# An adaLN-style attention and MoE block: mixing matrices loaded block by block, the scale row from a broadcast column, a key buffer zeroed by GpSimd, x loaded a group per iteration

### What is the reference?

```python
def cond(x, subjects, weights):
    return jnp.einsum('bct,bcd->bdt', x, weights[subjects])

def bitlinear(x, w):                      # per token: layernorm, quantise to 8 bits; ternary weights
    x_norm = subln(x)
    return jnp.einsum('bsd,od->bso', activation_quant(x_norm), weight_quant(w))

def attn(x, wq, wk, wv, wp):              # 16 heads of 16, causal, softmax
    q, k, v = (bitlinear(x, w) for w in (wq, wk, wv))
    ...
    return bitlinear(out, wp)

def ffn(x, router_w, gate_w, up_w, down_w):   # 16 experts, best 2 per token, F = 96
    ...

x = x + attn(cond(x, itok_B_0_7, L0_cond_weights), wq, wk, wv, wp)
x = x + ffn(cond(x, itok_B_1_198, L0_cond2_weights), router_w, gate_w, up_w, down_w)
```

### What does the change do?

The masked copies of GpSimd go: `bd1` and `bd2` are zeroed once, and for each group four DMAs per matrix put the 32x32 blocks on the diagonal straight from DRAM. `diag` goes: TensorE multiplies the scale column, broadcast to 128 columns, by the identity, tile by tile. kx[1] is zeroed by a GpSimd memset instead of two DMAs, vx by ScalarE instead of GpSimd. x is loaded one group per iteration instead of six groups in a row. The weights lie at first in x's later tiles, the gathered rows in qT, and the copy of the transposed weights moves behind the first centring. GpSimd issues the gathers earlier in its start-up.

```diff
-    mix_rows = [arena[:, KX_WORDS:KX_WORDS + 1024], arena[:, KX_WORDS + 1024:KX_WORDS + 2048]]
-    mix = [sb(f"mix{i}", [P, TILES + TG, SEQ]) for i in range(2)]
     bd1 = [sb(f"bd1_{i}", [P, TG, BT, SEQ]) for i in range(2)]
     bd2 = [sb(f"bd2_{i}", [P, TG, BT, SEQ]) for i in range(2)]
-    w_nat = arena[:, KX_WORDS + 2048:KX_WORDS + 4096].rearrange("p (w o d) -> p w o d", w=4, o=KC)
-    w_z = arena[:, KX_WORDS + 4096:KX_WORDS + 6144].rearrange("p (w o d) -> p w o d", w=4, o=KC)
-    w_q = arena[:, KX_WORDS + 6144:KX_WORDS + 7168].bitcast(bf16).rearrange("p (w o d) -> p w o d", w=4, o=KC)
+    w_nat = X[:, 16:24, :].rearrange("p (w o) d -> p w o d", w=4)
+    w_z = X[:, 24:32, :].rearrange("p (w o) d -> p w o d", w=4)
+    w_q = X[:, 12:16, :].rearrange("p t d -> p (t d)").bitcast(bf16).rearrange("p (w o d) -> p w o d", w=4, o=KC)
...
+    mix_rows = [qT[i][:, :, :].rearrange("p c t -> p (c t)") for i in range(2)]
...
-            def regroup(i, t0, t1, part):
-                put = mix_d[i][t0 * BT:t1 * BT, :]
-                sp.dma_start(put, mix_rows[i][t0 * BT:t1 * BT, :]).then_inc(mix_put[part], 16)
-                if part < 2:
-                    load_x(part)
-                sp.wait_ge(mix_put[part], 16)
-                sp.dma_start(mix[i][:, t0:t1, :], put.rearrange("b (c d) -> (b c) d", d=SEQ).rearrange("(t p) d -> p t d", p=P)).then_inc(mix_in[part], 16)
-
+            def load_bd(dst, i, g, done):
+
+                rows = mix_d[i].rearrange("(t b) (c d) -> b c t d", b=BT, d=SEQ)
+                for b in range(BT):
+                    sp.dma_start(dst[b * SEQ:(b + 1) * SEQ, :, b, :], rows[b][:, g * TG:(g + 1) * TG, :]).then_inc(done, 16)
+
+            def load_bd1(g):
+                if absent(g):
+                    return
+                wait(sp, y_ready, g, 2, 2, lag=2)
+                load_bd(bd1[g % 2], 0, g, bd1_in[g % 2])
+
+            def load_bd2(g):
+                if absent(g):
+                    return
+                if g == 0:
+                    sp.wait_ge(mix_put[2], 16)
+                    sp.wait_ge(bdz_ok, 2)
+                wait(sp, hT_ready, g, 2, 2, lag=2)
+                wait(sp, h_ready, g, 2, 2, lag=2)
+                load_bd(bd2[g % 2], 1, g, bd2_in[g % 2])
+
+            def next_x(g):
+                if absent(g):
+                    return
+                if g == 3:
+                    sp.wait_ge(wT_ps, 1)
+                sp.wait_ge(x_in[g % 2], (g // 2) * 16)
+                load_x(g)
+
+            def put_mix(i, t0, t1, part):
+                sp.dma_start(mix_d[i][t0 * BT:t1 * BT, :], mix_rows[i][t0 * BT:t1 * BT, :]).then_inc(mix_put[part], 16)
+
+            load_x(0)
             sp.wait_ge(mix_got[0], 16)
-            sp.wait_ge(mixz_ok, 1)
-            regroup(0, 0, TG, 0)
-            regroup(0, TG, TILES, 1)
+            put_mix(0, 0, TG, 0)
+            put_mix(0, TG, TILES, 1)
+            sp.wait_ge(bdz_ok, 1)
+            sp.wait_ge(mix_put[0], 16)
+            load_bd1(0)
+            load_x(1)
+            sp.wait_ge(mix_put[1], 16)
+            load_bd1(1)
             sp.wait_ge(mix_got[1], 16)
-            regroup(1, 0, TILES, 2)
+            put_mix(1, 0, TILES, 2)
             sp.dma_start(rw[:, :, :], w_router.rearrange("(c p) e -> p c e", p=P)).then_inc(rw_in, 16)
...
-                    sp.wait_ge((zero0_ok, zero1_ok)[g], (1, 16 * KC)[g])
+                    sp.wait_ge((zero0_ok, zero1_ok)[g], 1)
                 for h in range(HC):
                     rows = slice(h * HD, (h + 1) * HD)
                     sp.dma_start(kx[g % 2][rows, :, h, :], kT[rows, :, :]).then_inc(kx_in, 16)
 
-            def zero_kx1():
-                sp.wait_ge(wT_ps, 1)
-                sp.wait_ge(const_ok, 1)
-                zeros = pT[1][:, :, :].rearrange("p c i -> p (c i)")
-                for c in range(KC):
-                    sp.dma_start(kx[1][:, c, :, :], zeros.unsqueeze(1).to_broadcast([P, HC, GT])).then_inc(zero1_ok, 16)
...
             def iteration(it):
                 put_v(it - 1)
                 spread_v(it - 1)
+                load_bd1(it + 2)
+                load_bd2(it - 1)
                 spread_k(it)
-                if it == 0:
-                    zero_kx1()
-
-            for g in range(2, GROUPS):
-                sp.wait_ge(x_in[g % 2], (g // 2) * 16)
-                load_x(g)
+                next_x(it + 2)
...
+            for i in range(2):
+                last = g_.memset(bd1[i][:, :, :, :], 0.0)
+            last.then_inc(bdz_ok, 1)
+            for t_, v_ in ((ident, 0.0), (ones, 1.0), (ones_b, 1.0), (before, 1.0), (seen, 1.0), (own, 1.0), (half, -0.5)):
+                g_.memset(t_[tuple([slice(None)] * len(t_.shape))], v_)
+            pool.wait_ge(ids_in, 32)
+            for i, table in enumerate((w_mix1, w_mix2)):
+                g_.indirect_dma_start(mix_rows[i], None, table.rearrange("s c d -> s (c d)"),
+                                      bass.IndirectOffsetOnAxis(ap=ids[:, i:i + 1], axis=0)).then_inc(mix_got[i], 16)
+            pool.drain()
...
-            g_.memset(mix[0][:, :, :], 0.0).then_inc(mixz_ok, 1)
-            g_.memset(v_sb[:, :, :, :], 1.0)
-            g_.memset(vx[:, :, :, :], 0.0)
-            pool.wait_ge(mix_in[0], 16)
-
-            def spread(dst, i, g):
-
-                src = mix[i][:, bass.ds(g * TG, TG), :].unsqueeze(2).to_broadcast([P, TG, BT, SEQ])
-                return g_.tensor_tensor(dst[:, :, :, :], src, own[:, :].unsqueeze(1).unsqueeze(3).to_broadcast([P, TG, BT, SEQ]), ALU.mult)
-
-            def spread1(g):
-                if absent(g):
-                    return
-                if g == 1:
-                    pool.wait_ge(mix_in[1], 16)
-                wait(pool, y_ready, g, 2, 2, lag=2)
-                spread(bd1[g % 2], 0, g).then_inc(bd1_ok, 1)
-
-            def spread2(g):
-                if absent(g):
-                    return
-                if g == 0:
-                    pool.wait_ge(mix_in[2], 16)
-                wait(pool, hT_ready, g, 2, 2, lag=2)
-                wait(pool, h_ready, g, 2, 2, lag=2)
-                spread(bd2[g % 2], 1, g).then_inc(bd2_ok, 1)
+
+            def zero_kx1():
+
+                pool.wait_ge(z1_ok, 1)
+                g_.memset(kx[1][:, :, :, :], 0.0).then_inc(zero1_ok, 1)
...
-            def diag_(g):
-                if absent(g):
-                    return
-                wait(pool, s1_ok, g, 1, 1)
-                wait(pool, srow_ready, g, 1, 1, lag=1)
-                g_.tensor_tensor(diag[:, :, :], ident[:, :].unsqueeze(1).to_broadcast([P, TG, P]),
-                                 s1[:, :].unsqueeze(2).to_broadcast([P, TG, P]), ALU.mult).then_inc(diag_ok, 1)
...
-                diag_(it)
                 if it == 0:
-                    spread1(1)
+                    zero_kx1()
                 sub_max(it - 1, 0)
                 rstd_o(it - 2)
-                spread1(it + 2)
                 scatter(it - 4, 3)
                 sub_max(it - 1, 1)
                 sub_max(it - 1, 2)
-                spread2(it - 2)
...
+            a_.memzero(vx[:, :, :, :]).then_inc(vxz_ok, 1)
+
+            def copy_w():
+
+                act.wait_ge(wT_ps, 1)
+                for i in range(2):
+                    a_.activation(wT[:, 2 * i:2 * i + 2, :, :], ps_s[i][:, :].bitcast(bf16).rearrange("p (w c o) -> p w c o", w=2, c=KC), ACT.Copy).then_inc(wT_ok, 1)
...
+                if g < 2:
+                    act.wait_ge(mix_put[g + 1], 16)
...
+                if it == 0:
+                    copy_w()
...
-                    wait(pe, bd1_ok, g, 1, 1)
+                    pe.wait_ge(bd1_in[g % 2], 16 * BT * (g // 2 + 1))
...
-                wait(pe, diag_ok, g, 1, 1)
+                wait(pe, s1_ok, g, 1, 1)
                 wait(pe, srow_copied, g, 1, 1, lag=1)
                 wait(pe, h_copied, g, 2, 2, lag=3)
-                t_.matmul(ps_a[:, :], ones[:, :], diag[:, :, :].rearrange("p t q -> p (t q)"), start=True, stop=True).then_inc(srow_ready, 1)
+                for t in range(TG):
+                    last = t_.matmul(ps_a[:, t * P:(t + 1) * P], s1[:, t:t + 1].to_broadcast([P, P]), ident[:, :], start=True, stop=True)
+                last.then_inc(srow_ready, 1)
...
-                    wait(pe, bd2_ok, g, 1, 1)
+                    pe.wait_ge(bd2_in[g % 2], 16 * BT * (g // 2 + 1))
```

More of the change, by code:

```diff
@@ L129, in build_in @@
     s_p = sb("s_p", [P, TG])
-    diag = sb("diag", [P, TG, P])
     xq = sb("xq", [P, KC, GT], bf16)
@@ L195, in build_in @@
     ids_in, w_in, rw_in = sem("ids_in"), sem("w_in"), sem("rw_in")
-    mix_got, mix_put, mix_in = [[sem(f"{n}{i}") for i in range(m)] for n, m in (("mix_got", 2), ("mix_put", 3), ("mix_in", 3))]
+    mix_got, mix_put, bd1_in, bd2_in = [[sem(f"{n}{i}") for i in range(m)] for n, m in (("mix_got", 2), ("mix_put", 3), ("bd1_in", 2), ("bd2_in", 2))]
     x_in = [sem("x_in0"), sem("x_in1")]
```

(44 more changed lines are left out.)

### What does the profiler show before the change?

One profiled execution on the slowest core, in us unless ns is written; L12 is line 12 of the kernel. 1 busy time (PEld: TensorE's weight loads), 2 busy tenths in 40 slices (PEclk: granted clock), 3 DMA queues, 4 the chain that ended last, 5 costly groups with the idle time before them and its releaser, 6 DMA issues.

```text
span 466.7 us, 10912 instructions
## 1 busy us (share of the span) xinstructions
PE 323.6 (69%) x3195; PEld 244.4 (52%) x3209; DVE 279.8 (60%) x913; ACT 245.3 (53%) x579; POOL 254.4 (55%) x270
## 2 busy tenths in 40 slices
PE   0334747998988979898888540699799979980000
PEld 0222324675747647574656430598688968970000
DVE  2855228789899898989887746244334424441531
ACT  7233246878767876877786330366566646650000
POOL 8421211614765656575667856076656646675572
PEclk9958859999999999999999575699999989995555
DMA  5888974150534427072565676466646645616993
GB/s 181 222 186 222 308 140 108 29 115 1 143 93 97 115 49 187 23 173 63 139 163 162 179 198 255 125 171 174 176 135 177 174 133 160 173 32 210 349 387 133
DMA packets 77999, 73.05 MB, mean 157 GB/s; under 512 B 40058, under 2 KB 65023, under 8 KB 77824
## 3 DMA queue, kind: packets, MB, share of 16 engines
q1 hardware_dynamic: 66304, 48.22, 41.7%
q0 software_dynamic: 7296, 20.02, 11.9%
q10 hardware_dynamic: 4352, 4.20, 2.6%
HBM read 35.36 MB, written 30.62 MB: 141 GB/s over the span
## 4 chain that ended last, share of the span: by engine, by line
PE 24%; DVE 23%; DMA 16%; DVEq 12%; issue 12%; POOL 8%; SPq 3%; ACT 1%; POOLq 0%; ACTq 0%
PE bank L1347 8%; PE bank L1358 5%; DMA arena<-y_d 4%; DMA v_d<-v_sb 3%; POOL y_d L542 3%; PE bank L1340 3%; DMA mix_d<-arena 3%; DVEq L884 2%; DVE stats L892 2%; DMA X<-in_x 2%; DVEq L844 2%; DVE amax L845 2%; POOL arena L549 2%; DVE cen L885 2%; PE bank L1249 2%
## 5 line engine op out<-in xcount | busy, mean ns | idle before, releaser
L542 POOL DMA_INDIRECT y_d<-cen,di x79 | 77.7, 984 | 55.2 <-issue 32.0
L497 POOL DMA_INDIRECT routed<-hrow,posi x64 | 63.1, 985 | 20.1 <-issue 16.9
L1051 DVE SCALAR_TENSOR_TENSOR kT<-kT,hrow,bank 128x96 f32<-128x96 f32 x79 | 24.8, 314 | 79.3 <-ACT kT L737 78.5
L486 POOL TENSOR_TENSOR sc<-sc,mx 128x512 f32<-128x512 f32 x32 | 33.6, 1049 | 61.2 <-DVE mx L874 61.0
L1347 PE MATMUL bank<-arena,qT 128*128 x316 | 66.5, 334 | 0.0
L1347 PEld LDWEIGHTS bank<-arena,qT 128*128 128x128 f32 x316 | 51.2, 196 | 0.5 <-issue 0.4
L1340 PE MATMUL bank<-ident,hrow 128*128 128x128 f32 x158 | 31.5, 283 | 25.9 <-DMA hrow<-routed 20.0
L1358 PE MATMUL bank<-arena,sc 96*128 x158 | 47.9, 386 | 0.1
L732 ACT ACTIVATE qT<-bank 128x256 f32<-128x256 f32 x79 | 30.0, 380 | 26.3 <-PE bank L1340 26.1
L742 ACT ACTIVATE cen<-bank 128x256 f32<-128x256 f32 x79 | 30.3, 383 | 25.1 <-PE bank L1358 23.5
L1340 PEld LDWEIGHTS bank<-ident,hrow 128*128 128x128 f32 x158 | 22.5, 146 | 34.8 <-DMA hrow<-routed 20.4
(11 more groups left out here) (170 smaller groups left out, 774.0 us busy)
## 6 DMA issues: line engine op xcount, KB each, us to landing
hrow<-routed SPq DMA_DIRECT2D x79, 129.0 KB, 2.3
arena<-y_d SPq DMA_DIRECT2D x16, 512.0 KB, 5.4
v_d<-v_sb SPq DMA_DIRECT2D x8, 544.0 KB, 4.2
vx<-v_d SPq DMA_DIRECT2D x32, 136.0 KB
X<-in_x SPq DMA_DIRECT2D x8, 512.0 KB, 4.7
arena<-kT SPq DMA_DIRECT2D x64, 64.0 KB
arena<-pT SPq DMA_DIRECT2D x2, 2048.0 KB, 12.6
out_x<-X ACTq DMA_DIRECT2D x16, 256.0 KB, 5.3
```

The costliest lines, as they stand in the source:

```text
L486: g_.tensor_tensor(sc[t % 2][:, :, :], sc[t % 2][:, :, :], mx[t % 2][:, :].unsqueeze(2).to_broadcast([P, H, SEQ]), ALU.subtract).then_inc( ...
L497: g_.indirect_dma_start(routed, bass.IndirectOffsetOnAxis(ap=posi[g % 2][:, t, k:k + 1], axis=0), hrow[:, g % 2, t, k, :], None).then_inc( ...
L542: g_.indirect_dma_start(y_d, bass.IndirectOffsetOnAxis(ap=di[:, n:n + 1], axis=0), ye[n], None, bounds_check=Y_ROWS - 1, oob_is_err=False) ...
L1051: v.scalar_tensor_tensor(out=hh[n % 2], in0=sg[n % 2], scalar=xe[n][:, D + 1:D + 2], in1=bank[2 + n % 2][:, F:2 * F], op0=ALU.mult, op1=AL ...
```

### What were the times without the change?

| what | before |
|---|---|
| time, median of 3 (lowest to highest) | 471.29 us (470.4 to 474.69) |
| profiled execution: its time, its span | 468.66 us, 466.7 us |
| mean granted TensorE clock | 0.883 |
| busy: TensorE, VectorE, ScalarE, GpSimd | 323.6, 279.8, 245.3, 254.4 us |
| moved by DMA | 73.05 MB, 77,999 packets |
| v_d<-v_sb, 544 KB, issue to landing (median of 8) | 4.2 us |
| arena<-pT, the zero fill of kx1, 2 of 2048 KB | 12.6 us |

### What happened to the run time?

The kernel now needs 5.6% less time.

| | before | after |
|---|---|---|
| time, median of 10 runs each (lowest to highest) | 472.47 us (470.02 to 474.69) | 445.96 us (442.67 to 449.14) |
| ratio, 95% interval | 1 | 0.9441 [0.9407, 0.9476] |
| span of the profiled execution | 466.7 us | 446.1 us |
| busy: TensorE, VectorE, ScalarE, GpSimd | 323.6, 279.8, 245.3, 254.4 us | 324.9, 260.6, 248.9, 236.4 us |
| moved by DMA | 73.05 MB | 68.87 MB |

The account below looks back on a forecast made before the run. SyncE's queue was taken to bound the kernel up to about 66 us, then VectorE's stream with TensorE close behind. From 471.3 us, 13 at the start and 10 in the steady part came off: 448 us, range 434 to 463.

Parts of the forecast that it names:

- SyncE's queue bounds the start: Up to about 66 us: without zero fills ahead, the first v write falls from 15.81 to 5 to 8 us.
- The x loads stand ahead of the first k spread: Start, SyncE's queue: k of group 0 guessed scaled near 31 us, so its spread starts about 7 us earlier.
- 13 us at the start: Start: gain counted from the k spread about 7 us earlier and the v write 8 to 11 us shorter, partly overlapping.
- Three GpSimd products go: Steady part, per group: diag, bd1 and bd2 no longer stretch VectorE operations, each worth 0.7 to 0.9 us of VectorE.
- TensorE limits the gain: Steady part: three more small matmuls, about 0.4 us, hold the gain to 1.5 us in each of seven iterations, 10 us.
- Eight block loads a group: SyncE, each group: about 5 us more issue, placed where it waits for k, so nothing on the path.
- The expert stage stays: Expert stage: forecast to stay as it was, with no term in the sum.

### Why was the prediction right, and where its reasons were not?

The change made the kernel 5.6% faster (472.47 to 445.96 us, ratio 0.9441 [0.9407, 0.9476]); 448 us had been forecast. Two causes of about the same size bring it, each shown by itself.

**First cause: the 4 MB zero fill that stood ahead of the first v write on SyncE's queue.** With the fill, v's 544 KB took 15.8 us to land; ScalarE, which may not overwrite v before that, waited 6.65 us for it, and the other engines waited behind it, TensorE for 6.0 us. With the fill moved to GpSimd and nothing else changed, the kernel before took 457.8 us, ratio 0.970, and the write 3.8 us. With the fill alone put back into the new kernel the time was 459.5 us and the write 12.8 us. Either way that is 14 of the 26 us by the medians, each with 4 to 5 us of uncertainty. In the profiled executions the kernel before with its fill moved was 11.1 us ahead at the third group's and at the last group's k spread (the DMAs that put a group's scaled k into its buffer). The GpSimd fill that replaces it takes 6.9 us, starting at 29.3 us, and is done before the buffer is wanted for the second group (k spread at 55.7 us). The Trainium skill, "DMA: Bandwidth & Descriptors", section "Queues, rings and completion order", says that SyncE's queue has one ring on each of the 16 DMA engines, and that each engine takes the descriptors of a ring in order. The trace agrees so far: the two fills had landed by 59.3 us, the write issued behind them at 60.9 us, and the 16 DMA engines were busy for 94% of the time from 43.6 to 61.0 us. Not shown is what the place on the queue costs apart from the fill's traffic: no run put the fill on another queue. Nor would a faster write alone have won all of it: in the kernel's code ScalarE also waits, in the first group, for the fill to land before it overwrites the tile of zeros that the fill reads.

**Second cause: three GpSimd products per group that held VectorE.** The masked products for the two mixing matrices and the diagonal of scales take 1.04 us each. Beside them VectorE's four roundings took 1.96 us instead of 1.14, its small s_p product 0.93 instead of 0.23, and a third, small operation 0.81 on average instead of 0.23. Three products that nobody reads, put at the same places of the new kernel, brought back the long VectorE times and the old rhythm of 26.3 to 27.7 us a group (new: 24.7 to 25.8), and 458.5 us, 11 us more. The Trainium skill, "SBUF — State Buffer", section "SBUF: two separate sides", says that VectorE and GpSimd share one pair of ports; a GpSimd instruction, or a VectorE instruction in a mode that uses two ports or with two inputs in SBUF, holds it from start to end if it comes first, and the other blocks. The trace agrees in kind: the roundings, begun 0.01 us after the diagonal's product of 1.04 us, lose 0.82 us.

The two add up: at the last k spread the kernel after was 23.9 us ahead, and the single parts come to 11.1 us for the fill, 11.4 for the products and 1.0 for the order of the x loads.

Step by step:

- *SyncE's queue bounds the start; the first v write of 15.81 us falls to 5 to 8 us.* Right: 5.2 us.
- *The x loads stand ahead of the first k spread; k of group 0 is scaled near 31 us, so the spread starts about 7 us earlier.* Wrong. It started 1.4 us earlier (38.26 to 36.90). The guess was the time at which k is ready: VectorE finished scaling it at 36.85 us in the kernel before and at 36.88 us in the kernel after, so the x loads, through at 38.15 us, had held the spread for those 1.4 us only. With the x loads in a row again, and all else as changed, the spread started at 36.37 us, the later ones 1.0 us later than with the whole change, and the kernel took 448.5 us, ratio 0.951 [0.943, 0.958], not told apart from the change. The x loads were credited with a share that belonged to the fill.
- *13 us at the start.* 14.2 us by the third group's k spread. The size came out right although one of its two terms was wrong, which is partly luck: the fill alone gave 11.1 us of it, the products in the first rounds 1.6 us (three idle products put back made it that much later), and the x order 1.0 us, where an earlier k spread had been forecast to bring 7.
- *Three GpSimd products go, each worth 0.7 to 0.9 us of VectorE.* Right: 2.2 us a round of VectorE's busy time, and about 0.8 us a round for the diagonal alone when it was put back.
- *TensorE limits the gain to 1.5 us in each of seven rounds, 10 us.* The sum was right, the limit was set too low. The five rounds behind the third k spread won 1.5, 2.5, 2.5, 1.5 and 1.5 us, 9.7 together or 1.9 a round, nearly the 2.2 us that VectorE saves; by the start of the third k spread the products had been worth 1.6 us; and the three idle products cost 11 us in all. The extra 0.4 us of matmul did not come: four groups' scale rows took TensorE 4.2 us instead of 4.1 between 100 and 200 us, and its busy time over four rounds stayed at 97.4 us (before: 97.5). It is now busy for 97% of the steady rounds. Why two of the rounds won a microsecond more than the others was not traced.
- *Eight block loads a group, 5 us of SyncE issue, off the path.* Right in kind: 3.8 to 4.6 us of issue in the rounds that load both matrices, ended before the k spread could start. No run took the block loads away, so that they cost nothing at all is read from the timeline only.
- *The expert stage stays.* In instructions it did. In the profiled executions the lead shrinks from 23.9 us at the last k spread to 20.6 us at the end: TensorE takes 3.3 us longer for the same 1216 instructions, at a lower granted clock (0.75 against 0.80 up to the first expert load, 0.83 against 0.84 behind it). That the change causes this is not shown.

### What carries over to other kernels?

Zero large buffers with an engine that is idle at that time, not with a DMA on the queue that also carries the first data on the path: here one 4 MB fill cost 3% of the kernel by the medians. Whether another queue would have done as well was not tried. Where VectorE sets the rhythm, count a GpSimd product of this size at a fixed place as up to 0.8 us of VectorE time, whether or not anyone waits for its result; spare products at the old places are a quick way to price that. What stands in front of a step in the chain of waits need not be what it would have to wait for if that were gone: read when the step's own data is ready first.

### What did the runs show that was not expected?

The fill's cost was the same, within the noise, with the x loads spread out (459.5 us) and in a row (458.3 us): with x spread out, the next x load, behind the fill, is itself stuck for 5.24 us in SyncE's issue and delays the issue of the v write by 5.3 us (to 48.44 us), though the write then lands in 12.84 us instead of 15.80. Both ways v is there by 61.3 and 59.5 us.

A GpSimd product cost no more with a reader on the path than the VectorE operation beside it was stretched: with the diagonal and its reader back a round took 0.8 us longer, and the roundings 0.82 us. Three products without a reader brought back the gaps of the kernel before, whose products have readers, to 0.1 us.
